# The gate and up weights of a fused attention and FFN layer: eight transfers, one at the end of each of eight units, in place of two

## The diff under test

The two transfers of gate_w and up_w, issued by GpSimd at the end of unit 1, are left out. The loop over units 2 to 29 is split in two. The first loop has four passes of two units, units 2 to 9, and at the end of each of them GpSimd issues one transfer: rows k*128 to k*128+127 of the gate weights after the even unit, and of the up weights after the odd one. The second loop takes units 10 to 29 as before. Each transfer adds 16 to ffn_in, so TensorE waits for 8 x 16 = 128 in place of 32.

```diff
             unit(1, 1, FULL)
 
             pool.wait_ge(xt_lo, NT)
-            pool.dma_start(gate_w[:, :, :], gate_t.rearrange("(k p) f -> p k f", p=P)).then_inc(ffn_in, 16)
-            pool.dma_start(up_w[:, :, :], up_t.rearrange("(k p) f -> p k f", p=P)).then_inc(ffn_in, 16)
-            with pool.Fori(1, UNITS // 2 - 1) as p:
+            with pool.Fori(1, 1 + KT) as p:
+                for r, (dst, src) in enumerate(((gate_w, gate_t), (up_w, up_t))):
+                    unit(2 * p + r, r, FULL)
+                    k = p - 1
+                    pool.dma_start(dst[:, bass.ds(k, 1), :].rearrange("p k f -> p (k f)"),
+                                   src[bass.ds(k * P, P), :]).then_inc(ffn_in, 16)
+            with pool.Fori(1 + KT, UNITS // 2 - 1) as p:
                 for r in range(2):
                     unit(2 * p + r, r, FULL)
             unit(UNITS - 2, 0, FULL)
...
             pe.wait_ge(oq_norm, UNITS * HG * TT)
-            pe.wait_ge(ffn_in, 32)
+            pe.wait_ge(ffn_in, 2 * KT * 16)
```

## The program it belongs to

```python
def attn(x):                                  # x: (4, 512, 512) float32
    q, k, v = (x @ dequant(codes, scales) ...)   # 32, 8 and 8 heads of 128
    q, k = rope(q), rope(k)
    scores = einsum('bhqd,bhkd->bhqk', q, k) * 128 ** -0.5 + causal_mask
    out = einsum('bhqk,bhkd->bhqd', softmax(scores), v)
    return out.reshape(b, s, 4096) @ dequant(o_codes, o_scales)

def ffn(x):
    gate = silu(einsum('bsd,fd->bsf', x, gate_w) * gate_s)   # gate_w: (1376, 512) int32
    up = einsum('bsd,fd->bsf', x, up_w) * up_s               # up_w: (1376, 512) int32
    return einsum('bsf,df->bsd', gate * up, down_w) * down_s

x = x + layernorm(attn(layernorm(x)))
x = x + layernorm(ffn(layernorm(x)))
```

## The kernel as it stood

| | before |
|---|---|
| device time, median of three | 1525.85 us |
| span of the profiled execution | 1530.4 us |
| TensorE (PE) busy | 1427.8 us, 93% |
| VectorE (DVE) busy | 1096.3 us, 72% |
| ScalarE (ACT) busy | 994.9 us, 65% |
| GpSimd (POOL) busy | 1000.8 us, 65% |
| packets of the hardware queue, share of 16 engines | 71.3% |
| packets of the software queue, share of 16 engines | 1.9% |
| chain that ended last | PE 71%, DMA 8%, SP's queue 7%, issue 6% |

### Profiler output for the unedited kernel

How to read it: one execution, slowest core, us unless ns; L and a number is a source line. 1 busy time by engine, 2 the same in 40 slices (tenths; PEclk the granted TensorE clock), 3 DMA queues, 4 the chain that set the end, 5 groups by cost and what they waited for, 6 DMA issues and landing times.

```text
span 1530.4 us, 40795 instructions
## 1 busy us (share of the span) xinstructions
PE 1427.8 (93%) x11104; PEld 851.8 (56%) x11104; DVE 1096.3 (72%) x2469; ACT 994.9 (65%) x2582; POOL 1000.8 (65%) x704
## 2 busy tenths in 40 slices
PE   5778899999999999999999999999999967999998
PEld 2444466556556665666566656665666643454543
DVE  7746577777777777777777777777777786776744
ACT  2566577777777777777777777777777862332321
POOL 2467678878887787888788878887888851110100
PEclk9999999999999999999999999999999998999999
DMA  8379989989888888888899888988989864011000
GB/s 268 67 150 163 168 168 173 165 162 169 168 160 165 167 172 160 168 169 167 157 166 169 164 160 162 165 161 158 169 165 172 167 123 91 14 48 42 15 28 28
DMA packets 522609, 217.10 MB, mean 142 GB/s; under 512 B 478944, under 2 KB 480704, under 8 KB 522432
## 3 DMA queue, kind: packets, MB, share of 16 engines
q1 hardware_dynamic: 519968, 210.53, 71.3%
q0 software_dynamic: 2464, 4.23, 1.9%
HBM read 55.32 MB, written 4.19 MB: 39 GB/s over the span
## 4 chain that ended last, share of the span: by engine, by line
PE 71%; DMA 8%; SPq 7%; issue 6%; POOL 3%; DVE 2%; ACT 2%; DVEq 0%; POOLq 0%; ACTq 0%
PE ps_p L813 7%; PE ps_p L815 7%; PE ps_p L814 7%; PE ps_p L837 6%; DMA ot<-o_parts 6%; PE ps_p L838 6%; PE ps_s L1049 4%; PE ps_s L1048 4%; PE ps_s L850 3%; PE ps_s L851 3%; PE ps_s L852 3%; PE ps_o L866 3%; PE ps_o L868 3%; PE ps_o L867 3%; PE ps_p L1062 2%
## 5 line engine op out<-in xcount | busy, mean ns | idle before, releaser
L511 POOL TENSOR_TENSOR p_lo<-prob,p_hi 128x1280 f16<-128x1280 f32 x128 | 335.8, 2623 | 179.2 <-ACT p_hi L659 146.5
L1139 DVE SCALAR_TENSOR_TENSOR y<-ps_p,wo_scale,y 128x512 f32<-128x512 f32 x512 | 380.5, 744 | 81.5 <-PE ps_p L838 79.2
L650 ACT ACTIVATE prob<-prob,exp_bias 128x512 f32<-128x512 f32 (+3 forms) x512 | 285.5, 558 | 12.5
L1152 DVE CUSTOM_DVE_ANT_0 prob<-ps_s,mask 128x512 f32<-128x512 f32 (+3 forms) x512 | 237.0, 482 | 70.5 <-PE ps_s L852 69.4
L813 PE MATMUL ps_p<-x_hi,w_hi 128*128 128x512 f16 x640 | 245.2, 383 | 3.6 <-DVE w_lo L1073 1.5
L837 PE MATMUL ps_p<-ot,wo 128*128 128x512 f16 x512 | 198.8, 388 | 49.9 <-DMA ot<-o_parts 41.7
L814 PE MATMUL ps_p<-x_lo,w_hi 128*128 128x512 f16 x640 | 244.9, 383 | 0.0
L815 PE MATMUL ps_p<-x_hi,w_lo 128*128 128x512 f16 x640 | 244.8, 382 | 0.0
L866 PE MATMUL ps_o<-v_hi,ffn_w 128*128 128x128 f16 x1280 | 221.2, 219 | 9.1 <-DVE rot L1127 8.1
L867 PE MATMUL ps_o<-v_lo,ffn_w 128*128 128x128 f16 x1280 | 221.0, 219 | 0.0
L868 PE MATMUL ps_o<-v_hi,ffn_w 128*128 128x128 f16 x1280 | 221.0, 219 | 0.0
(11 more groups left out here) (102 smaller groups left out, 2942.5 us busy)
## 6 DMA issues: line engine op xcount, KB each, us to landing
swap<-other SPq DMA_DIRECT2D x320, 128.0 KB, 2.7
w_code<-w_codes SPq DMA_DIRECT2D x36, 384.0 KB, 3.3
w_scale<-w_scales SPq DMA_DIRECT2D x36, 384.0 KB, 4.6
o_code<-o_codes SPq DMA_DIRECT2D x35, 256.0 KB, 2.9
swap<-x SPq DMA_DIRECT2D x16, 256.0 KB, 2.8
out<-z SPq DMA_DIRECT2D x16, 256.0 KB, 2.0
ffn_w<-x SPq DMA_DIRECT2D x3, 1024.0 KB, 9.5
ffn_w<-p_hi SPq DMA_TRANSPOSE x128, 3.5
```

What stands on the lines that cost most here:

```text
L511: pool.tensor_tensor(p_lo[:, :], prob[:, hp, :], p_hi[:, :], ALU.subtract).then_inc(p_lod, 1)
L650: act.activation(prob[:, hp, a:a + w], prob[:, hp, a:a + w], ACT.Exp, bias=exp_bias[:, hp, i:i + 1], scale=-1.0, accum_out=exp_sum[:, hp, ...
L1139: dve.scalar_tensor_tensor(tile, ps_p[:, bank, :], scale, tile, ALU.mult, ALU.add).then_inc(o_add, 1)
L1152: dve.tensor_tensor_reduce(prob[:, hp, P_AT[i]:P_AT[i] + w], ps_s[:, bank, col:col + w], mask[:, S - w:], -SCORE_SCALE, NO_MINIMUM, ALU.ad ...
```

## On the chip

About level: a run takes 0.3% less time than it did.

The changed kernel takes 1522.12 us, the median of 20 runs (1516.98 to 1527.14 us), against 1527.28 us for the kernel before in the same sessions (20 runs, 1523.58 to 1531.27 us). The ratio is 0.997, 95% interval [0.9957, 0.9982]. The change is faster by 0.3%, and the interval allows 0.2 to 0.4%. The forecast was 13.7 us; the medians show 5.2 us.

What follows compares the result with a forecast made beforehand. TensorE was taken to bound the kernel, fed by the transfers. 16.9 us removed less 3.2 us added gives 13.7 us gained, so 1525.85 - 13.7 = 1512.2 us; predicted 1512 us, between 1507 and 1521 us.

Steps and rivals of the forecast that it cites:

- The place of the damage before: Unit after the two large transfers: p_hi transpose holds the sync queue 14.31 us, followers come late, TensorE runs dry.
- 16.9 us removed: Unit after the pair lasts 53.9 us against 37.0 us as a rule; the change was to remove that excess.
- An eighth of the pair's time for each piece, 3.1 us: At unit ends: the pair takes 24.8 us, so each piece about 3.1 us, delaying transposes by up to that.
- 0.4 us of each delay comes through, 3.2 us in all: At eight unit ends TensorE has some work in hand, so 0.4 us per piece reaches it, 3.2 us added.
- Issuing is free: GpSimd's issue of each piece costs nothing, since that engine then idles for 2.32 us before p_lo.
- Full delays as the way to a slower kernel, 1534 us: No slack at unit ends: 24.8 us added against 16.9 us removed, kernel 1534 us; chance of slower 0.04.

## Looking back

### Why the prediction was right in its direction and wrong in its size

The main cause of the measured outcome: the pair of large transfers costs some 12 us, not 16.9, and the eight small ones cost some 7.5 us at the units' ends, not 3.2, so about 12.1 - 7.5 = 4.6 us is gained. Without any gate and up transfer the kernel is 0.79% faster than before [0.52, 1.07], with the eight it is 0.30% faster [0.18, 0.43], and with the eight issued one head earlier in each unit it is 0.80% faster [0.55, 1.05]. The traces agree with the sizes. The stretch from the end of unit 1 to the end of unit 10, in which all the transfers fall, takes 343.3 to 350.1 us in three traces with the pair, 337.2 and 338.2 us in two with the eight, and 330.5 and 330.7 us with none or with tiny ones.

- **The place of the damage before: right.** The prediction named the unit behind the pair, with a transpose of p_hi that holds the sync queue for 14.31 us and TensorE running dry. With the pair left out that unit lasts 36.3 us in place of 53.9 us, and a second pair in the middle of the kernel made a second long unit, of 49.8 us.
- **16.9 us removed: mis-sized.** The term was the excess of that unit in one execution, and that execution was a dear one. Three other looks at a unit behind a pair show 48.6, 49.3 and 49.8 us, an excess of 12 to 13 us over 36.3 to 37.0 us. The timed runs say the same: leaving the pair out saves 12.1 us, and a second pair costs 11.8 us, each between 8 and 16. The profiled execution, with its span of 1530.4 us, was some 5 us longer than the median of 20, and the prediction read the excess without asking whether it was typical. This took 4.8 us from the gain.
- **An eighth of the pair's time for each piece, 3.1 us: short as a landing, sound as a bound on the delay.** The pieces took a median of 6.0 us to land. Pieces with a twentieth of the bytes took 3.1 to 3.2 us, so about half of the 6.0 us is there whatever the size, and the share of the pair's time left it out. As "up to 3.1 us" of delay on the queue it held: over that stretch of nine units the transposes of p_hi and p_lo hold the sync queue for 125.5 us with the pieces and for 109.4 us without, 2.0 us for each piece.
- **0.4 us of each delay comes through, 3.2 us in all: the term that failed worst.** It was argued from a window in which TensorE was busy for all of 5.00 us behind a unit's end. Busy in one window is not slack: it does not tell how late the next input may come. The eight cost 7.5 us by the timed difference, between 3 and 12, and a second eight 9.6 us, between 6 and 13, so 0.9 to 1.2 us each. TensorE's wait for the transposed attention output over those nine units is 9.6 us with them and 2.3 us without. This took another 4.3 us.
- **Issuing is free: right.** GpSimd's issue took 0.79 us in idle time. Eight transfers with a twentieth of the bytes, in the same places, left the nine units at 330.7 us, against 330.5 us with none. The Trainium skill, page "DMA: Bandwidth & Descriptors", section "Anatomy of one DMA — SWDGE (gpsimd) path", gives each such transfer about 2 us of fixed cost, mostly completion latency. The tiny ones landed in 3.1 to 3.2 us here, above that figure, and their latency stood on no path, since nothing waits for these weights before the FFN.
- **Full delays as the way to a slower kernel, 1534 us: did not come.** The pair would have had to cost less than the pieces. It cost more: the gap was 4.6 us, a third of the 13.7 us forecast.

How a piece delays the output is seen on the sync queue. At the end of unit 2 the transposes of p_hi and p_lo take 2.52 and 3.23 us beside the first piece, and 1.80 and 1.53 us in the run without loads. Over all eight units that follow a piece these two take 41.6 us in place of 28.2. The queue takes them one after another (p_lo starts at 178.77 us, when p_hi's 176.13 + 2.52 us are over), and the transpose of the attention output, for which TensorE waits, stands behind them. The Trainium skill, page "DMA: Bandwidth & Descriptors", section "Queues, rings and completion order", says that each transfer engine serves its queues in turn, a packet at a time. By that rule a transfer of another queue takes turns from the transposes as long as it runs, and the stretched transposes agree with it.

The queue loses about the same time however the bytes are cut and placed: its transposes of p_hi and p_lo gain 12 to 15 us with the pair, 16 us with the eight and 14 us with the eight one head earlier. What reaches TensorE is not the same: some 12 us of it with the pair, some 7.5 us with the eight, and with the eight one head earlier nothing that the timed runs can tell from zero, or 4.1 us by the trace. So the gain of cutting is that a part of the same delay stays hidden.

What stays open: the timed runs leave the cost of the pieces one head earlier within about 6 us of zero, and the trace's 4.1 us lies inside that. That the place matters is shown by the two intervals, which do not meet. Why it matters isn't shown. At a unit's end a piece meets the loads of weight codes and scales, 384 KB each, issued 0.9 us after it; one head earlier it doesn't, and yet the queue loses 14 us in place of 16. So that meeting explains little of the delay on the queue, and the likelier reason, which no run isolates, is that the transposed attention output can come later there before TensorE needs it.

### What to carry to other kernels

Before a stall is billed from one trace, set that execution's own time beside the timed median, or look at a second trace: here a unit of 53.9 us was typically 49, and a third of the forecast gain was the excess of one execution. Cutting a background transfer into pieces does not take its delay off an in-order queue: here the transposes lost 12 to 16 us in every arrangement. It can hide a part of the delay, and how much depends on the place, so try more than one: the same eight pieces one head earlier made the kernel 7.6 us faster, between 3 and 12. Judge slack by how early inputs land before they are used, not by a busy engine.

### What the runs showed of the hardware

- Executions of one kernel spread by 0.5 to 0.7% (before: 1523.58 to 1531.27 us in 20 runs). That spread is wider than the effect of 5.2 us. A pair of profiles differed by 13.9 us where the medians differed by 5.2 us.
- The same pair of transfers stretched the transpose of p_hi behind it to 14.31 us once, to 8.52 and 9.22 us at the same place in two other traces, and to 9.22 us in the middle of the kernel. The up transfer landed in 24.8 us in the first case and in 21.3 us with only the loop split. What made the first case dear is open.
- Two transfers of 1376 KB or eight of 344 KB on GpSimd's queue took about the same time from the sync queue's transposes, 12 to 16 us, and eight of 16 KB took 2.3 us, which is about what traces differ by.
- TensorE's granted clock fell with its idle time. Over 137.5 to 190 us it averaged 0.87 of full speed before, with TensorE idle for 14.4 us, and 1.00 in the run without loads. A mean of 0.87 is some of the stretch at the lower of the two levels, 1.2 GHz. The fall comes behind the idle time: from 160 to 165 us TensorE was busy for 0.10 us, and from 165 to 170 us its clock was 0.51. So the stall cost more than its wait: over the nine units TensorE was busy for 327.6 us before and 323.5 us without loads, for the same work. The windows, before and then without loads:

```profile
137.50:190.00 52.50, 38.12 (x301) 22.91 (x300) 26.62 (x58) 26.36 (x69) 29.82 (x21) 0.87 0.97 167
```

```profile
137.50:190.00 52.50, 51.40 (x434) 31.75 (x432) 41.31 (x91) 39.46 (x106) 42.89 (x28) 1.00 0.91 178
```
